# A three-stage decoder layer on one core: value products turned round into four column tiles

## The chip, the cores and the metric

The kernel runs on one core of a Trainium2 chip. The metric is the device time in microseconds (us) of one execution. A core has five engines that run side by side, each with its own instruction queue, and wait for one another through semaphores: TensorE (PE in the profile, its weight loads PEld), VectorE (DVE), ScalarE (ACT), GpSimd (POOL) and SyncE (SP, which here only starts DMAs).

## What is computed

The input x is 32 sequences of 256 tokens with 512 features. Three stages follow one another, each added to its input and each behind a layer norm. All arithmetic is float32.

```
x = x + attn(layernorm(x))            # 16 heads of 32, q = k = v, causal softmax
x = x + xattn(layernorm(x), ctx, ...) # similarity to ctx, two softmaxes, features @ W_qv + b_qv
x = x + ffn(layernorm(x), ...)        # token shift, sigmoid(r) * (relu(k)^2 @ W_v)

def attn(x):                          # per sequence and head
    w = q @ k.T / sqrt(32); w = where(causal, w, min)
    return softmax(w) @ v
```

The change is in `softmax(w) @ v`, and in the order of the work around it.

## The kernel before

Tokens lie on the 128 partitions in two blocks (TT = 2). One pass of the loop, here called a step, works on four sequences at once: sequence p = i + 1 is normalised ("pre"), n = i goes through attention ("att"), m = i - 1 through cross attention ("xa"), l = i - 2 through the feed-forward part ("ffn"). 32 sequences take 34 steps and a bit; the middle ones run in a loop, so every step there issues the same instructions.

Each engine has a hand-written order in its own `step`, and the engines are tied together only by semaphores. PSUM is cut into four banks of scores (`ps_scores`, one for each of the R = 4 heads of a group) and four general banks T0, T1, D0, D1. The profile prints T and D without the number. The table `FILLS` says which results go through a general bank, in which order; from it `claim` (PE waits until the previous content was read), `wait_filled` and `wait_drained` work out their semaphore values.

Attention works by groups g = 0 to 3 of four heads. For one group:

- `score_passes` (L919, L923): PE makes the scores of the four heads, four row tiles of 32 partitions, 256 and then 128 columns per head. The scores are symmetric before the mask, since q = k, so these 384 columns cover the causal half with the keys on the partitions.
- `exp_scores` (L443): ACT takes exp of all 1536 columns into `probs`. It waits until the value products of the group before have read `probs`.
- `mask` (L357): POOL zeroes the upper halves of the diagonal blocks.
- `value_blocks` (L942): PE multiplies. The stationary operand is a 128x128 block of probabilities, the moving one 64 columns: the 32 columns of a head's V and 32 columns of ones that lie behind `xn`. So one product gives the values and, 32 times over, the sum of the probabilities. A group has 12 such products. Each is true float32, which the trace shows as two matmul records, so 24. The result has tokens on the partitions.
- `scale_values` (L669, L671): DVE takes the reciprocal of the sums and multiplies into `x1`.

`xn` is also what `turn("xT", ...)` transposes (L865) for the scores. Most other products (L873) split float32 numbers into a high and a low part of type fp32r and add three passes.

The end of a step and the start of the next matter for the change. PE makes `merged_features(0)` and `(1)` (banks h0 and h1), the transposes of ctx (`cT`), the scores of group 1 of sequence p and the value products of group 0 of p. The next step begins with the transposes of `y`, then the similarity product (24 matmuls into bank T0), the scores of group 2 and the values of group 1, then the k product of the feed-forward part. Meanwhile DVE adds h1 to `x1b` (L707), makes the layer norm statistics of y (L712, L638, L640), the low parts of `cT` (L618), and after POOL's root (L349) the normalised y (L645). From the transposed y, ACT makes `prev` (L480), DVE mixes it with y (L655), ACT and DVE split the result (L417, L625), and that is what the k product takes.

Of the kernel before, what the change touches and what calls it, by code (L numbers as in the profile page):

```python
# [30 lines left out]
P = 128  # L31
# [50 lines left out]
def build(nc, x, ctx_in, w_sim, b_sim, w_qv, b_qv, w_r, w_k, w_v, mu_r, mu_k, out):  # L82
    with ExitStack() as stack:
# [13 lines left out]
        per_row = sb("per_row", [P, P], F32R)  # L97
# [20 lines left out]
        x_res = sb("x_res", [P, TT, D])  # L118
        tmp = [sb(f"tmp{n}", [P, D]) for n in range(2)]
# [26 lines left out]
        var = {n: sb(f"var_{n}", [P, TT]) for n in "xey"}  # L146
        rstd = {n: sb(f"rstd_{n}", [P, TT]) for n in "xey"}
# [174 lines left out]
        def _(pool):  # L322
# [6 lines left out]
            pool.memset(x_res[:, 0, 0:P], 2.0 / P).then_inc(consts_ready, 1)  # L329
# [16 lines left out]
            def root(n, b):  # L346

                pool.wait_ge(var_done[n], b + 1)
                pool.tensor_tensor(rstd[n][:], var[n][:], neg_half[:], ALU.pow).then_inc(rstd_done[n], 1)  # L349
# [65 lines left out]
        def _(act):  # L415
# [43 lines left out]
            def step(i, on):  # L459
# [34 lines left out]
                if "att" in on:  # L494
                    exp_scores(n, 1, "pv0", i - 1)
                if first_step:
# [4 lines left out]
                    copy(per_row[:], x_res[:, 0, 0:P]).then_inc(b_hi, 1)  # L501
# [13 lines left out]
                if "att" in on:  # L515
                    exp_scores(n, 2, "pv1", i)
# [3 lines left out]
                if "ffn" in on:  # L520
# [8 lines left out]
                    split_hi("ka", kaT, l, i, "k")  # L529
                if "xa" in on:  # L530
                    wait_filled(act, "aT", i)
                    copy(aT[0], half(ps[BANK["aT"]][:])).then_inc(aT_hi, 1)
                if "att" in on:
                    exp_scores(n, 3, "pv2", i)
# [10 lines left out]
                if "xa" in on:  # L545
                    psum_hi("hq", hqT, hqT_hi, i)
                    split_hi("eh", ehT, m, i, "hq")
# [34 lines left out]
                if "pre" in on:  # L582
                    if "att" in on:
                        exp_scores(p, 0, "pv3", i)
# [11 lines left out]
        def _(dve):  # L596
# [37 lines left out]
            def layernorm_moments(n, b):  # L634
# [5 lines left out]
                dve.tensor_scalar(var[n][:], moments[n][:, :, 1], EPS, None, ALU.add).then_inc(var_done[n], 1)  # L640
# [22 lines left out]
            def scale_values(n, g):  # L663

                if g == 0:
                    wait(dve, x1b_copied, 16 * n)
                wait_filled(dve, f"pv{g}", n if g else n - 1)
                o = ps[BANK[f"pv{g}"]][:].rearrange("p (t r d) -> p t r d", t=TT, r=R)
                dve.reciprocal(r_den[:, g, :, :], o[:, :, :, HD]).then_inc(den_ready, 1)  # L669
                dve.wait_ge(den_ready, G * n + g + 1)  # L670
                last = dve.tensor_tensor(x1[:, :, g * P:(g + 1) * P].rearrange("p t (r d) -> p t r d", r=R),  # L671
                                         o[:, :, :, 0:HD], r_den[:, g, :, :].unsqueeze(3).to_broadcast([P, TT, R, HD]),
# [3 lines left out]
            def step(i, on):  # L676
# [74 lines left out]
                if "att" in on:  # L751
                    scale_values(n, 1)
# [10 lines left out]
                if "att" in on:  # L763
                    scale_values(n, 2)
                if "ffn" in on:
                    split_lo("ka", kaT, l)
                if "xa" in on:
                    dve.wait_ge(aT_hi, m + 1)
                    dve.tensor_tensor(aT[1], half(ps[BANK["aT"]][:]), aT[0].bitcast(F32), ALU.subtract)\
                        .then_inc(drained[BANK["aT"]], 1)  # L770
                if "xa" in on:
                    wait_filled(dve, "ub", i)
                    dve.tensor_reduce(ub_neg_max[:], ps[BANK["ub"]][:, 0:S], AX.X, ALU.max, negate=True)\
                        .then_inc(ub_max_ready, 1)
                if "pre" in on:
# [9 lines left out]
                if "xa" in on:  # L785
# [16 lines left out]
                    split_lo("eh", ehT, m)  # L802
                if "att" in on:
                    scale_values(n, 3)
                    dve.wait_ge(x_res_loaded, 16 * (n + 1))
                    wait_drained(dve, "pv2", i)
# [4 lines left out]
                if "pre" in on and "att" in on:  # L811
                    wait_filled(dve, "pv3", i)
                    normalise("x", lambda t: xn[:, t, 0:D], lambda t: x_in[:, t, :], p)
                if "att" in on:
# [9 lines left out]
                if "ffn" in on:  # L824
                    gate(0)
                    gate(1)
# [6 lines left out]
                if "att" in on:  # L833
                    if "pre" in on:

                        dve.wait_ge(normed["x"], TT * (p + 1))
                    normalise("e", lambda t: e[:, t, :], lambda t: x1[:, t, :], n)
# [10 lines left out]
                if "xa" in on:  # L848
# [4 lines left out]
                    stats_y(0)  # L853
                    add_features(1)
                    stats_y(1)
                    layernorm_moments("y", m)
                if "att" in on:
                    psum_lo("cT", cT, cT_hi, 2, n, i)
# [4 lines left out]
        def _(pe):  # L863
# [63 lines left out]
            def head(k, h):  # L927

                v = xn[:, k, h * HD:(h + 1) * HD]
                return bass.AP(tensor=v.tensor, offset=v.offset, ap=[list(v.ap[0]), [D - h * HD, 2], [1, HD]])  # L930

            def value_blocks(b, g, i):
# [3 lines left out]
                pe.wait_ge(probs_masked, G * b + g + 1)  # L936
                for t in range(TT):
                    for r in range(R):
                        at = (t * R + r) * 2 * HD
                        for k in range(t + 1):  # L940
                            cols = slice((k + t) * P, (k + t + 1) * P)
                            last = pe.matmul(dst[:, at:at + 2 * HD], probs[:, r, cols], head(k, g * R + r),  # L942
                                             start=k == 0, stop=k == t)
                            if (t, r, k) == (TT - 1, R - 1, t):
                                last.then_inc(filled[BANK[name]], 1)
# [10 lines left out]
            def step(i, on):  # L956
# [27 lines left out]
                if "ffn" in on:  # L984
                    pe.wait_ge(normed["y"], TT * (l + 1))
                    turn("yT", lambda t, c: y[:, t, c * P:(c + 1) * P], i)
                if "xa" in on:
# [3 lines left out]
                    dst = claim("sim", i)  # L991
                    for t in range(TT):
                        for c in range(C):
                            last = product(dst[:, t * S:(t + 1) * S], parts(ewT, ALL, c, slice(t * P, (t + 1) * P)),
                                           parts(cT, ALL, c, ALL), c == 0, c == C - 1)
                    last.then_inc(filled[BANK["sim"]], 1)
# [3 lines left out]
                if "att" in on:  # L1000
                    score_passes(n, 2)
                    value_blocks(n, 1, i)
# [15 lines left out]
                if "att" in on:  # L1018
                    score_passes(n, 3)
                    value_blocks(n, 2, i)  # L1020
# [7 lines left out]
                if "xa" in on:  # L1028
                    broadcast_u()
                if "ffn" in on:  # L1030
# [14 lines left out]
                if "att" in on:  # L1045
                    value_blocks(n, 3, i)
                if "ffn" in on:
                    pe.wait_ge(split["ka"], 2 * (l + 1))
                    weighted("v", kaT, "wvT", 0)
                    weighted("v", kaT, "wvT", 1)  # L1050
                if "xa" in on:
# [4 lines left out]
                    for t in range(TT):  # L1056
                        pe.matmul(claim(f"h{t}", i)[:], per_row[:], b_pair[:], start=True, stop=False)  # L1057
# [21 lines left out]
                if "xa" in on:  # L1079
# [3 lines left out]
                    merged_features(1)  # L1083
                if "att" in on:
                    pe.wait_ge(ctx_loaded, 16 * (n + 1))
                    turn("cT", lambda t, c: ctx_sb[:, t, c * P:(c + 1) * P], i)
# [24 lines left out]
```

## Time and profile before

| | us |
|---|---|
| median of 3 runs | 1963.63 (1963.48 to 1969.58) |
| profiled execution, its own time | 1967.02 |
| its span | 1965.3 |
| PE busy | 1918.6 (98%) |
| DVE busy | 1343.1 (68%) |
| ACT busy | 921.7 (47%) |
| POOL busy | 617.7 (31%) |

The page of the profile gives the busy time of each engine, the span in 40 slices and the chain of work that ended last. A row of the timeline has the start, the time from the start of the first to the end of the last instruction of the row, the engine, the line, the operation, the result and its source, the shape and a count; behind it in brackets idle time and who ended it. Records of matmuls overlap, since they are pipelined: what one of a series costs is the distance between starts, not its own length.

### The profile page before, as it was taken

The numbers are of one execution on the slowest core, as the hardware profiler recorded it, in microseconds if no ns is written. First come the engines' busy times: TensorE is split into PE (matmuls) and PEld (weight loads), VectorE is DVE, ScalarE is ACT, GpSimd is POOL, SyncE is SP. The second block draws the span as 40 slices with busy tenths as digits, with TensorE's granted clock in tenths as the row PEclk, the third lists the DMA queues.
The fourth block names the chain that finished last, engine by engine and source line by source line (L and its number), as shares of the span: only waits on it lengthen the run. The fifth ranks groups of instructions, "written<-read, shape, count | busy, mean of one in ns | idle before, by whom it ended". The sixth has DMA issues, their size and how long they took to land.

```text
span 1965.3 us, 37478 instructions
## 1 busy us (share of the span) xinstructions
PE 1918.6 (98%) x13424; PEld 1710.9 (87%) x13424; DVE 1343.1 (68%) x2867; ACT 921.7 (47%) x1588; POOL 617.7 (31%) x690
## 2 busy tenths in 40 slices
PE   6799999999999999999999999999999999999987
PEld 5788889988889988889988889988889998889976
DVE  3477677677677667677667767667767667777664
ACT  3354444554444554444554444554444554444542
POOL 2332333332333332333333323333223333232321
PEclk7699999999999999999999999999999999999988
DMA  5111101111101111101111101111101111101000
GB/s 203 44 44 43 53 21 50 47 53 43 53 21 53 43 53 43 53 21 53 43 53 43 53 21 53 43 53 43 53 23 51 43 53 43 53 32 43 33 22 22
DMA packets 44085, 92.06 MB, mean 47 GB/s; under 512 B 3488, under 2 KB 3488, under 8 KB 44064
## 3 DMA queue, kind: packets, MB, share of 16 engines
q1 hardware_dynamic: 43744, 91.24, 13.2%
q0 software_dynamic: 320, 0.53, 0.2%
q8 instruction: 14, 0.23, 0.1%
q14 instruction: 7, 0.06, 0.0%
HBM read 58.20 MB, written 16.78 MB: 38 GB/s over the span
## 4 chain that ended last, share of the span: by engine, by line
PE 97%; DVE 1%; ACT 1%; POOL 1%; issue 0%; POOLq 0%; DVEq 0%; ACTq 0%
PE D L873 43%; PE T L873 21%; PE D L942 19%; PE T L865 6%; PE ps_scores L919 4%; PE ps_scores L923 1%; PE D L865 1%; PE D L1057 1%; PE T L964 1%; ACT probs L443 0%; POOL probs L357 0%; DVE y L645 0%; DVE wrT_lo L601 0%; DVE xn L645 0%; POOL area_e L406 0%
## 5 line engine op out<-in xcount | busy, mean ns | idle before, releaser
L942 PE MATMUL D<-xn,probs 128*128 128x64 f32 x3072 | 378.4, 281 | 6.0 <-POOL probs L357 4.7
L942 PEld LDWEIGHTS D<-xn,probs 128*128 128x128 f32 x3072 | 364.4, 197 | 18.3 <-issue 5.7
L357 POOL TENSOR_SCALAR_AFFINE_SELECT probs<-probs 128x512 f32<-128x512 f32 x256 | 156.7, 636 | 338.0 <-ACT probs L443 338.0
L443 ACT ACTIVATE probs<-ps_scores,neg_shift 128x1536 f32<-128x1536 f32 x128 | 196.9, 1538 | 134.8 <-PE D L942 133.8
L417 ACT ACTIVATE area_m<-tmp 128x512 fp32r<-128x512 f32 x128 | 80.9, 632 | 206.6 <-DVE tmp L688 191.2
L406 POOL TENSOR_TENSOR area_e<-tmp,area_e 128x512 fp32r<-128x512 f32 x64 | 81.5, 1298 | 292.4 <-ACT area_e L417 292.4
L873 PE MATMUL D<-wqv_hi,area_x 128*128 128x512 f32 x512 | 168.6, 390 | 0.0
L873 PE MATMUL D<-wrT_hi,area_x 128*128 128x512 f32 x512 | 166.9, 397 | 0.0
L873 PE MATMUL T<-wvT_hi,area_k 128*128 128x512 f32 x512 | 166.5, 396 | 0.0
L873 PE MATMUL D<-wqv_hi,area_e 128*128 128x512 f32 x512 | 166.0, 395 | 0.0
L349 POOL TENSOR_TENSOR rstd_e<-var_e,neg_half 128x2 f32<-128x2 f32 x32 | 35.9, 1122 | 386.3 <-DVE var_e L640 386.3
L417 ACT ACTIVATE area_k<-tmp 128x512 fp32r<-128x512 f32 x128 | 80.6, 630 | 143.6 <-DVE tmp L688 135.9
L688 DVE SCALAR_TENSOR_TENSOR tmp<-wqv,hc 128x512 f32<-128x512 f32 x128 | 142.7, 1155 | 0.1
L707 DVE TENSOR_TENSOR x<-D,x1b 128x512 f32<-128x512 f32 x64 | 44.3, 692 | 122.2 <-PE D L873 122.2
L417 ACT ACTIVATE area_c<-T 128x512 fp32r<-128x512 f32 x96 | 53.8, 595 | 156.9 <-PE T L865 156.9
L364 POOL TENSOR_TENSOR x<-x,y 128x512 f32<-128x512 f32 x64 | 95.0, 1505 | 100.4 <-DVE y L683 100.4
L873 PEld LDWEIGHTS D<-wrT_hi,area_x 128*128 128x128 f32 x512 | 96.1, 188 | 21.5
L873 PEld LDWEIGHTS D<-wqv_hi,area_x 128*128 128x128 f32 x512 | 96.2, 188 | 20.4
L873 PEld LDWEIGHTS T<-wvT_hi,area_k 128*128 128x128 f32 x512 | 96.2, 188 | 19.6
L873 PEld LDWEIGHTS D<-wqv_hi,area_e 128*128 128x128 f32 x512 | 96.2, 188 | 19.2
L669 DVE RECIPROCAL r_den<-D 128x8 f32<-128x8 f32 x128 | 26.4, 206 | 115.5 <-PE D L942 109.6
L873 PE MATMUL T<-area_m,wkT_hi 128*128 128x256 f32 x512 | 99.1, 294 | 4.4 <-DVE area_m L625 2.5
(174 smaller groups left out, 4560.9 us busy)
## 6 DMA issues: line engine op xcount, KB each, us to landing
e<-in_x SPq DMA_DIRECT2D x32, 512.0 KB, 3.9
ctx_sb<-in_ctx SPq DMA_DIRECT2D x32, 512.0 KB, 3.4
x_res<-in_x SPq DMA_DIRECT2D x32, 512.0 KB, 4.7
x1b<-x SPq DMA_DIRECT2D x32, 512.0 KB, 3.3
out<-x SPq DMA_DIRECT2D x64, 256.0 KB, 2.0
wqv<-in_L_xattn_W_qv SPq DMA_DIRECT2D x4, 512.0 KB, 7.4
x1b<-in_L_ffn_W_k SPq DMA_DIRECT2D x1, 512.0 KB, 4.2
y<-in_L_ffn_W_k SPq DMA_DIRECT2D x1, 512.0 KB, 6.3
```

The source lines that it names most:

```text
L349: pool.tensor_tensor(rstd[n][:], var[n][:], neg_half[:], ALU.pow).then_inc(rstd_done[n], 1)
L357: last = pool.affine_select(out=diag, in_=diag, compare_op=ALU.is_ge, fill=0.0, base=0, pattern=[[0, R], [1, P]], channel_multiplier=-1)
L364: pool.tensor_tensor(x2[:, t, :], x2[:, t, :], y[:, t, :], ALU.add).then_inc(out_ready, 1)
L406: pool.tensor_tensor(ewT[1][:, 2 * h:2 * h + 2, :], half(tmp[h][:]), ewT[0][:, 2 * h:2 * h + 2, :].bitcast(F32), ALU.subtract)\
L417: return act.activation(dst, src, ACT.Copy)
L443: act.activation(probs[:], ps_scores[:, :, 0:3 * P], ACT.Exp, bias=neg_shift[:], scale=SCALE)\
L688: dve.scalar_tensor_tensor(tmp[c % 2][:], wqv4[:, c, :], hc[:, c:c + 1], wqv1[:, c, :], ALU.mult, ALU.add).then_inc(f_ready["weff"], 1)
L707: dve.tensor_tensor(x2[:, t, :], ps[BANK[f"h{t}"]][:], x1b[:, t, :], ALU.add)\
L865: return pe.transpose(dst, src, ident[:])
L873: yield pe.matmul(dst, lhs[x], rhs[w], start=start and n == 0, stop=stop and n == 2)
L919: pe.matmul(ps_scores[:, r, 0:S], rows[:, 0:P], rows, start=True, stop=True)
L942: last = pe.matmul(dst[:, at:at + 2 * HD], probs[:, r, cols], head(k, g * R + r), start=k == 0, stop=k == t)
```

## The change

The value products are turned round. In the new `values`, V is the stationary operand, 128 partitions by 32 columns for each head, and the probabilities are moving, 256 and then 128 columns. The four heads of a group write to partitions 0, 32, 64 and 96 of a bank, that is, to four column tiles of the PE array. A second part does the same with the block of ones as stationary operand, which gives the sums. This is 16 float32 products in a group where there were 12. The result has the features on the partitions, in a new fill `pt{g}`. ACT copies it into the new tile `vT` (`keep_values`), PE turns it back with four transposes (`turn_values`) into the old fill `pv{g}`, and DVE scales from there as before, with values and sums in other columns. `exp_scores` now waits for `pt{g}`.

The order changes around it. The similarity product is cut in halves: one half stands first in the step, then the transposes of y, those of group 0, the other half. The group 0 turn and scale of sequence n thus lie in step n, as before, but the others come later than the old values. The transposes of ctx stand between the two merged feature products. DVE scales groups 1 to 3 later, does the gate of ffn (`gate`) earlier, normalises e earlier, and makes the low parts of `cT` before it adds h1. The banks are dealt out anew. `per_row` shrinks to one column that is broadcast, and the variances share a tile.

```diff
 FILLS = {
-    "T0": [("sim", "xa"), ("k0", "ffn"), ("aT", "xa"), ("v0", "ffn"), ("xT0", "pre"), ("eT0", "att"), ("cT0", "att")],
-    "T1": [("yT1", "ffn"), ("ub", "xa"), ("hq0", "xa"), ("v1", "ffn"), ("xT1", "pre"), ("eT1", "att"),
...
-    "D0": [("pv1", "att"), ("k1", "ffn"), ("r1", "ffn"), ("pv3", "att"), ("h0", "xa"), ("pv0", "pre")],
-    "D1": [("yT0", "ffn"), ("pv2", "att"), ("r0", "ffn"), ("hq1", "xa"), ("h1", "xa")],
+    "T0": [("sim", "xa"), ("k0", "ffn"), ("aT", "xa"), ("pt3", "att"), ("pv3", "att"), ("xT0", "pre"), ("eT0", "att"),
+           ("cT0", "att")],
+    "T1": [("yT1", "ffn"), ("pt2", "att"), ("r0", "ffn"), ("hq0", "xa"), ("v1", "ffn"), ("xT1", "pre"), ("eT1", "att"),
...
+    "D0": [("pv0", "att"), ("pt1", "att"), ("k1", "ffn"), ("pv2", "att"), ("hq1", "xa"), ("h0", "xa"), ("pt0", "pre")],
+    "D1": [("yT0", "ffn"), ("pv1", "att"), ("ub", "xa"), ("r1", "ffn"), ("v0", "ffn"), ("h1", "xa")],
...
+            def keep_values(n, g, at):
+
+                wait_filled(act, f"pt{g}", at)
+                if g > 1:
+                    wait_filled(act, f"pv{g - 1}", at)
+                elif g == 0 and (not isinstance(n, int) or n > 0):
+                    wait_filled(act, "pv3", at)
+                copy(vT[:], ps[BANK[f"pt{g}"]][:]).then_inc(drained[BANK[f"pt{g}"]], 1)
...
-            def value_blocks(b, g, i):
+            def values(b, g, i):
+
+                name = f"pt{g}"
+                dst = claim(name, i)
+                pe.wait_ge(probs_masked, G * b + g + 1)
+                for part in range(2):
+                    for k in range(TT):
+                        for r in range(R):
+                            at = D if part else (g * R + r) * HD
+                            last = pe.matmul(dst[r * HD:(r + 1) * HD, part * S + k * P:(part + 1) * S],
+                                             xn[:, k, at:at + HD], probs[:, r, 2 * k * P:(2 + k) * P],
+                                             start=k == 0, stop=k == TT - 1)
+                last.then_inc(filled[BANK[name]], 1)
+
+            def turn_values(n, g, i):
 
                 name = f"pv{g}"
                 dst = claim(name, i)
-                pe.wait_ge(probs_masked, G * b + g + 1)
+                if BANK[f"pt{g}"] != BANK[name]:
+                    wait_drained(pe, f"pt{g}", i)
                 for t in range(TT):
...
+                    for part in range(2):
+                        at = part * S + t * P
+                        last = transpose(dst[:, (2 * t + part) * P:(2 * t + part + 1) * P], vT[:, at:at + P])
+                last.then_inc(filled[BANK[name]], 1)
```

PE, from the scores of group 1 at the end of a step to the k product of the next, before. D and T are the general banks, `y` is what is transposed, `area_c,area_e` the two sides of the similarity product:

```order
L919 MATMUL ps_scores<-xT 128x256 x4
L923 MATMUL ps_scores<-xT 128x128 x4
L942 MATMUL D<-xn,probs 128x64 x12
L232 UNCONDITIONAL_BRANCH
...
L865 MATMUL D<-ident,y 128x128 x4
...
L865 MATMUL T<-ident,y 128x128 x4
...
L873 MATMUL T<-area_c,area_e 128x256 x24
```

The same place of PE after the change:

```order
L941 MATMUL ps_scores<-xT 128x256 x4
L945 MATMUL ps_scores<-xT 128x128 x4
L958 MATMUL D<-probs,xn 32x256 x4
L958 MATMUL D<-probs,xn 32x128 x4
L958 MATMUL D<-probs,xn 32x256 x4
L958 MATMUL D<-probs,xn 32x128 x4
L235 UNCONDITIONAL_BRANCH
...
L895 MATMUL T<-area_c,area_e 128x256 x12
...
L887 MATMUL D<-ident,y 128x128 x4
...
L887 MATMUL T<-ident,y 128x128 x4
...
L887 MATMUL D<-ident,vT 128x128 x4
L895 MATMUL T<-area_c,area_e 128x256 x12
```

Half of the similarity product now stands ahead of the transposes of y, and the turn of group 0 (from `vT`) behind them. The transposes of ctx, which stood ahead of the first row of before, are now further up, between the two merged products.

DVE, the end of a step and the start of the next, before (`x<-D,x1b` adds a bank of features, `area_c<-T,area_c` makes the low parts of `cT`):

```order
L707 TENSOR_TENSOR x<-D,x1b 128x512
L712 BN_STATS stats_y<-x 128x6
L638 BN_AGGR moments_y<-stats_y 128x2 x2
L640 TENSOR_SCALAR var_y<-moments_y 128x2
L618 TENSOR_TENSOR area_c<-T,area_c 128x512 x2
L232 UNCONDITIONAL_BRANCH
...
L645 TENSOR_SCALAR y<-x,moments_y,rstd_y 128x512 x2
```

And after:

```order
L637 TENSOR_TENSOR area_c<-T,area_c 128x512 x2
L726 TENSOR_TENSOR x<-D,x1b 128x512
L731 BN_STATS stats_y<-x 128x6
L657 BN_AGGR moments_y<-stats_y 128x2 x2
L659 TENSOR_SCALAR var<-moments_y 128x2
L235 UNCONDITIONAL_BRANCH
...
L664 TENSOR_SCALAR y<-x,moments_y,rstd 128x512 x2
```

The low parts of `cT` moved from between the variance and the normalising to ahead of the addition of h1.

## Rows read from the trace of the kernel before

**Rows 1.** Page of the profile: busy time of each engine, share of the span, instructions.

```profile
PE 1918.6 (98%) x13424; PEld 1710.9 (87%) x13424; DVE 1343.1 (68%) x2867; ACT 921.7 (47%) x1588; POOL 617.7 (31%) x690
```

**Rows 2.** Page: the chain that ended last, share of the span by engine.

```profile
PE 97%; DVE 1%; ACT 1%; POOL 1%; issue 0%; POOLq 0%; DVEq 0%; ACTq 0%
```

**Rows 3.** Timeline of PE over one step: start, length, line, operation, count.

```profile
1001.84 1.03 PE L865 MATMUL T<-ident,ctx_sb 128*128 128x128 f32 x8
...
1003.67 2.89 PE L942 MATMUL D<-xn,probs 128*128 128x64 f32 x24
1006.40 0.60 PE L865 MATMUL D<-ident,y 128*128 128x128 f32 x4
...
1007.20 3.11 PE L873 MATMUL T<-area_c,area_e 128*128 128x256 f32 x24
1010.23 0.71 PE L919 MATMUL ps_scores<-xT 32*128 32x256 f32 x8
...
1013.80 0.48 PE L873 MATMUL T<-area_m,wkT_hi 128*128 128x256 f32 x2
...
1023.32 0.61 PE L865 MATMUL T<-ident,a 128*128 128x128 f32 x4
1023.76 0.61 PE L964 MATMUL T<-ident,u 128*128 128x128 f32 x4
...
1032.68 2.79 PE L942 MATMUL D<-xn,probs 128*128 128x64 f32 x24
1035.28 0.47 PE L873 MATMUL T<-wvT_hi,area_k 128*128 128x512 f32 x1
1035.60 0.39 PE L873 MATMUL T<-wvT_lo,area_k 128*128 128x512 f32 x1
1035.83 0.63 PE L873 MATMUL T<-wvT_hi,area_k 128*128 128x512 f32 x2
...
1060.55 1.03 PE L865 MATMUL T<-ident,ctx_sb 128*128 128x128 f32 x8
```

**Rows 4.** Timeline in narrow windows: the matmuls and weight loads of one `score_passes`.

```profile
1002.80 0.50 PE L919 MATMUL ps_scores<-xT 32*128 32x256 f32 x4
...
1003.12 0.39 PE L919 MATMUL ps_scores<-xT 32*128 32x256 f32 x4
1003.34 0.40 PE L923 MATMUL ps_scores<-xT 32*128 32x128 f32 x8
...
1002.80 0.31 PEld L919 LDWEIGHTS ps_scores<-xT 32*128 32x128 f32 x8 [0.17 <-issue]
```

**Rows 5.** Page, costliest groups: busy time, mean ns of one, idle before.

```profile
L942 PE MATMUL D<-xn,probs 128*128 128x64 f32 x3072 | 378.4, 281 | 6.0 <-POOL probs L357 4.7
...
L417 ACT ACTIVATE area_c<-T 128x512 fp32r<-128x512 f32 x96 | 53.8, 595 | 156.9 <-PE T L865 156.9
```

**Rows 6.** Timeline of DVE from the last feature bank on.

```profile
1002.04 0.69 DVE L707 TENSOR_TENSOR x<-D,x1b 128x512 f32<-128x512 f32 x1 [1.30 <-PE D L873]
...
1003.90 0.17 DVE L640 TENSOR_SCALAR var_y<-moments_y 128x2 f32<-128x2 f32 x1
1003.97 1.28 DVE L618 TENSOR_TENSOR area_c<-T,area_c 128x512 fp32r<-128x512 f32 x2
1005.17 1.00 DVE L645 TENSOR_SCALAR y<-x,moments_y,rstd_y 128x512 f32<-128x512 f32 x2
...
1006.84 0.42 DVE L671 TENSOR_TENSOR x<-D,r_den 128x256 f32<-128x256 f32 x1
...
1009.00 0.88 DVE L655 SCALAR_TENSOR_TENSOR tmp<-D,mu_k_col,prev 128x256 f32<-128x256 f32 x2 [1.73 <-ACT prev L480]
...
1011.17 2.00 DVE L625 TENSOR_TENSOR area_m<-tmp,area_m 128x512 fp32r<-128x512 f32 x2
```

**Rows 7.** Timeline of POOL: the root of y's variances.

```profile
1004.15 0.70 POOL L349 TENSOR_TENSOR rstd_y<-var_y,neg_half 128x2 f32<-128x2 f32 x1 [2.56 <-DVE var_y L640]
```

**Rows 8.** Timeline of ACT: exp behind the value products of group 0.

```profile
1006.60 1.54 ACT L443 ACTIVATE probs<-ps_scores,neg_shift 128x1536 f32<-128x1536 f32 x1 [2.00 <-PE D L942]
```

More of the change, by code:

```diff
@@ L96, in build @@
         b_pair = sb("b_pair", [P, D], F32R)
-        per_row = sb("per_row", [P, P], F32R)
+        per_row = sb("per_row", [P, 1], F32R)
         w2_col = sb("w2_col", [P, C])
@@ L500, in step @@
                     copy(b_pair[:], x1[:, 0, :]).then_inc(b_hi, 1)
-                    copy(per_row[:], x_res[:, 0, 0:P]).then_inc(b_hi, 1)
+                    copy(per_row[:], x_res[:, 0, 0:1]).then_inc(b_hi, 1)
                 if "ffn" in on:
@@ L774, in step @@
                         .then_inc(ub_max_ready, 1)
+                    dve.wait_ge(aT_hi, m + 1)
+                    dve.tensor_tensor(aT[1], half(ps[BANK["aT"]][:]), aT[0].bitcast(F32), ALU.subtract)\
+                        .then_inc(drained[BANK["aT"]], 1)
+                if "att" in on:
+                    scale_values(n, 2)
                 if "pre" in on:
@@ L983, in step, with similarity @@
                 first_step = isinstance(i, int) and i == 0
-                if "ffn" in on:
-                    pe.wait_ge(normed["y"], TT * (l + 1))
-                    turn("yT", lambda t, c: y[:, t, c * P:(c + 1) * P], i)
+                def similarity(t):
+                    dst = ps[BANK["sim"]]
+                    for c in range(C):
+                        last = product(dst[:, t * S:(t + 1) * S], parts(ewT, ALL, c, slice(t * P, (t + 1) * P)),
+                                       parts(cT, ALL, c, ALL), c == 0, c == C - 1)
+                        if (t, c) == (TT - 1, C - 1):
+                            last.then_inc(filled[BANK["sim"]], 1)
                 if "xa" in on:
@@ L990, in step @@
                     wait_drained(pe, "cT1", i - 1)
[L991 to L996, printed above, removed]
+                    similarity(0)
+                if "ffn" in on:
+                    pe.wait_ge(normed["y"], TT * (l + 1))
+                    turn("yT", lambda t, c: y[:, t, c * P:(c + 1) * P], i)
+                if "att" in on:
+                    turn_values(n, 0, i)
+                if "xa" in on:
+                    similarity(1)
                 if first_step:
@@ L1001, in step @@
                     score_passes(n, 2)
-                    value_blocks(n, 1, i)
+                    values(n, 1, i)
                 if first_step:
@@ L1018, in step @@
                 if "att" in on:
+                    turn_values(n, 1, i)
                     score_passes(n, 3)
-                    value_blocks(n, 2, i)
+                    values(n, 2, i)
                 if "xa" in on:
@@ L1029, in step @@
                     broadcast_u()
+                if "att" in on:
+                    turn_values(n, 2, i)
                 if "ffn" in on:
@@ L1045, in step @@
                 if "att" in on:
-                    value_blocks(n, 3, i)
+                    values(n, 3, i)
                 if "ffn" in on:
@@ L1049, in step @@
                     weighted("v", kaT, "wvT", 0)
+                if "att" in on:
+                    turn_values(n, 3, i)
+                if "ffn" in on:
                     weighted("v", kaT, "wvT", 1)
@@ L1056, in step @@
                     for t in range(TT):
-                        pe.matmul(claim(f"h{t}", i)[:], per_row[:], b_pair[:], start=True, stop=False)
+                        pe.matmul(claim(f"h{t}", i)[:], per_row[:].to_broadcast([P, P]), b_pair[:], start=True, stop=False)
                         features(t, hqT, lambda c: parts(wqv2, ALL, c, ALL), False)
@@ L1086, in step @@
                     turn("cT", lambda t, c: ctx_sb[:, t, c * P:(c + 1) * P], i)
+                if "xa" in on:
+                    merged_features(1)
                 if "pre" in on:
                     score_passes(p, 1)
-                    value_blocks(p, 0, i)
+                    values(p, 0, i)
             steps(pe, step)
```

75 lines of the change are left out of this document (35 added, 40 removed).

## The prediction, made before the changed kernel ran

> **What bounds the kernel now.** I read the busy times first [rows 1]: PE is busy for 98% of the span, the next engine for 68%. A busy PE can still be one that only waits with a long record, so I went on to the chain that ended last [rows 2]: 97% of it is PE. Then the timeline of PE over one step [rows 3]. A step takes 1060.55 - 1001.84 = 58.71 us, and in it each group of instructions starts where the one before runs out. So what PE saves in a step is saved in the span, until another engine's result comes too late. 32 steps of 58.71 us are 1879 of the 1965.3 us of the span; the rest is filling and emptying.
>
> The value products of a group are 24 records in 1006.40 - 1003.67 = 2.73 us, or 0.114 us each, though each only moves 64 columns. A transpose, with 128 moving columns, costs the same 0.11 (four from 1023.32 to 1023.76, 0.44) [rows 3]. So the value products don't pay for their moving columns but for their weights, a 128x128 block for each record. The change takes that away: its stationary operands are 32 columns wide, and the probabilities move.
>
> **Value products.** Three groups a step stand behind scores and take 2.73 us each; the fourth, between two other products, takes 1035.28 - 1032.68 = 2.60 [rows 3]. Together 3 x 2.73 + 2.60 = 10.79 us.
>
> The new products have no row in this trace, since nothing here uses column tiles. The nearest rows are the scores, four row tiles with the same moving widths (256 and 128 columns), the same float32 with two records a product, and the same order of heads [rows 4]. Four records start together at 1002.80, the next four at 1003.12, then the narrow ones at 1003.34, and the value products at 1003.67. So four tiles do run at once: the second four of 256 columns take 0.22, the narrow eight 0.11 for each four and 0.11 more to leave the tiling, and the first four 0.10 more, for weights that nothing hid. One part of `values` is thus 2 x 0.22 + 2 x 0.11 = 0.66 if the column tiles run together like the row tiles. Two parts are 1.32. Add about 0.13 for leaving the mode and for the first, short weights: 1.45, and 1.55 for group 3, which also enters from the full array. Sum: 3 x 1.45 + 1.55 = 5.90.
>
> The bounds: with all overheads of the scores on each part (0.87 twice, and 0.11 more) a group takes 1.85; with no change of mode paid beyond the streams it is 1.35. If the four tiles don't run together at all, the records queue: eight products of 256 and eight of 128 columns are 16 records at 0.22 and 16 at 0.11, 5.28 us. I take 1.45, because the scores differ only in the direction of the tiles.
>
> The Trainium skill bears on this (TensorE: Matmul & The Clock Gate, "Measured speedup vs the span model"): three column tiles were measured at 2.38 times one, within some 5 ns of row tiling, and four row tiles at 3.07 times. By 3.07 a group's 5.28 us would become an estimate of 1.72, 0.27 above mine, and the time, with three groups that pay it, some 26 us above my forecast.
>
> **Turning back.** Four transposes a group, at 0.44 [rows 3]: 4 x 0.44 = 1.76 us a step. ACT's copy of the bank takes 0.595 [rows 5], four a step, 76 us in all on an engine that is at 47%. It isn't on the path where PE has other work between `values` and `turn_values`, and the order gives it some: half a similarity product and the transposes of y for group 0, the whole k product for group 1, a v product for group 3. Only group 2 has little, four transposes of a and two float32 products of u, together 0.9 us [rows 3] against 0.2 + 0.6 for the copy. Should ACT be busy there, PE waits for it and so do the turn and the r product behind it; I put 0.1 on that, bounds 0 and 0.4.
>
> **The order.** Between float32 and fp32r products PE loses a little: the first fp32r product behind the values of group 3 takes 1035.60 - 1035.28 = 0.32, the next 1035.83 - 1035.60 = 0.23 [rows 3]. The change adds three such borders (similarity in halves, ctx between the merged products, turn 3 between the v products): 0.27 us. The smaller `per_row`, the shared variances and the other columns of the scaling change no count of work on PE, nor a shape on DVE: nothing.
>
> Gross saving of a step: 10.79 - 5.90 - 1.76 - 0.27 = 2.86 us.
>
> **What comes late next.** The transposes of y wait for the normalised y, and that for the last feature bank. Before, the bank is done when the transposes of ctx start, 1001.84; DVE adds it at 1002.04, has the variances at 1003.90, POOL's root runs from 1004.15 to 1004.85, DVE normalises from 1005.17 to 1006.17 (the low parts of `cT` stand between), and PE starts on y at 1006.40 [rows 3, 6, 7]. That is 4.56 us, of which only some 0.1 or 0.2 is slack. After, DVE has no `cT` in between and can start about 1004.95, so the chain is 4.34. But PE has less to do in it: ctx has moved ahead, scores 0.87 (1002.80 to 1003.67), values 1.45, half a similarity product 3.03 / 2 = 1.51 and its border 0.09 make 3.92. PE waits 0.42 us in each step, where before it had work.
>
> Behind it the next chain: before, y's transposes start at 1006.40 and the low half that k needs is done at 1011.17 + 2.00 = 1013.17, while k starts at 1013.80 [rows 3, 6]. After, PE needs only 0.80 + 0.44 + 1.60 + 0.87 + 1.45 = 5.16 us from y to k. DVE scales group 0 first, which can't start before 0.80 + 0.44 + 0.2 = 1.44 and takes 0.66 (from the release at 1006.60 to 1007.26 [rows 6, 8]). From the mix to the split it takes 1011.17 - 1009.00 = 2.17, so the split starts at 4.27 and its halves end at 5.3 and 6.3, at the pace of that row, when k starts at 5.16 and wants the second half six products (0.72) later. POOL works beside that row and will be done by then, so I expect it faster; I put 0.1 on this, bounds 0 and 0.5.
>
> **Sum.** 2.86 - 0.42 - 0.1 - 0.1 = 2.24 us a step, 72 us for the 32 steps: span 1965.3 to 1894, the profiled execution's own time 1967.02 to 1895, and the median of the runs, 3.4 us lower than that execution, 1963.6 - 71.7 = 1892.
>
> **The forecast's own range.** At 1.85 a group three groups cost 1.2 more, the fourth is absorbed by the wait for y: saving 1.04, 1930. At 1.35 and no small waits: 3.26 gross, of which the longer wait for y takes 0.52, 2.74, 1876; if y's chain turns out shorter as well, 3.2 and 1861.
>
> **Rivals.**
>
> 1. Weights of column tiles are not hidden. Every column tile takes in all 128 partitions, so a load for the next tile may have to wait for products in flight, where eight weight loads of the scores ran within 0.31 us beside the products [rows 4]. Each of the eight fours of records of a group would then pay the 0.10 of the first one in the scores: 1.45 + 0.8 = 2.25, with the turn 2.69, what a group costs now. The borders and small waits remain, 0.5 us a step: 1963.6 + 16 = 1980, slower. It decides from 0.7 us of unhidden loads a group on. For it speaks that no row shows column tiles; against it that in the value products of before loads run beside products on all rows, at 0.114 a record. The rule behind it stands in the Trainium skill (TensorE: Matmul & The Clock Gate, "The mechanism"): weight loads overlap products in flight only when the row group differs. The trace of before disagrees for the full array, where they do overlap.
>
> 2. The column tiles don't run together, or two at a time, because four streams of 128 partitions are asked for at once, where the scores together read 128. Two at a time: 2.64 + 0.13 + 0.44 = 3.21 a group, 0.5 more than now, with 0.5 of borders 2.5 us a step: 2044. One at a time: 5.28 + 0.57 = 5.85, 3.2 more a group: 2380.
>
> 3. The products run as forecast, but the chains behind y take more: DVE at 68% and ACT at 47% serve the same work in less time, and a late scaling or copy delays the next claim of a bank. At 1.1 us a step lost beyond the sum: 1.1 saved, 1928; up to 1950.
>
> **Chances.** The forecast 0.74, rival 3 beyond the forecast's own range 0.08, rival 1 0.08, rival 2 0.07, no difference for other reasons 0.03. The range 1868 to 1942 holds 0.72 of the first and 0.07 of the third. Two times of this kernel can be told apart from 0.3% on, 6 us. Faster by more: 0.82. Within it: 0.04. Slower: 0.14.
>
> **What would show it.** In the timeline of the new kernel: four records of L958 that start within some 20 ns and sets that follow at 0.22 and 0.11 (rival 2 is out), the first row of `values` to the first of what follows 1.45 us (rival 1: 2.2), four transposes of `vT` in 0.44, a gap of some 0.4 us ahead of the transposes of y with DVE y as the releaser, a step of 56.5 us, and PE below 98%. A step near 58 with sets at 0.22 would be rival 3, and the row with the largest wait on PE would name its place. The forecast is wrong if records of different heads start one behind the other.

## The result, and the profile after

The changed kernel takes 1887.3 us (median of 4 runs, 1886.5 to 1888.7) against 1964.9 (4 runs), ratio 0.9602, 95% interval 0.9584 to 0.9620: 77.6 us faster, where 72 were forecast. Its profiled execution has a span of 1885.4 us.

The page of the changed kernel answers [rows 1] and [rows 5]. PE has 1536 more matmul records and is still busy for 101 us less. DVE runs the same 2867 instructions and is busy for 39 us more; single groups moved either way (the low parts of `area_k`, L625 before and L644 after, take 1541 ns each where they took 698). ACT has its 128 copies on top. Both engines stay well below PE's 96%.

```profile
PE 1817.3 (96%) x14960; PEld 1518.6 (81%) x14960; DVE 1381.7 (73%) x2867; ACT 984.4 (52%) x1716; POOL 631.2 (33%) x690
```

The timeline of PE over a step, as [rows 3]:

```profile
1008.35 1.03 PE L887 MATMUL T<-ident,ctx_sb 128*128 128x128 f32 x8
...
1012.05 0.71 PE L941 MATMUL ps_scores<-xT 32*128 32x256 f32 x8
1012.59 0.40 PE L945 MATMUL ps_scores<-xT 32*128 32x128 f32 x8
1012.92 1.51 PE L958 MATMUL D<-probs,xn 128*32 128x256 f32 x32
1014.36 1.70 PE L895 MATMUL T<-area_c,area_e 128*128 128x256 f32 x12
1016.15 0.65 PE L887 MATMUL D<-ident,y 128*128 128x128 f32 x4
...
1017.07 0.60 PE L887 MATMUL D<-ident,vT 128*128 128x128 f32 x4
1017.43 1.67 PE L895 MATMUL T<-area_c,area_e 128*128 128x256 f32 x12
1019.03 0.71 PE L941 MATMUL ps_scores<-xT 32*128 32x256 f32 x8
...
1019.89 1.51 PE L958 MATMUL D<-probs,xn 128*32 128x256 f32 x32
1021.80 0.50 PE L895 MATMUL T<-area_m,wkT_hi 128*128 128x256 f32 x2 [0.40 <-DVE area_m L644]
...
1027.65 0.60 PE L887 MATMUL D<-ident,vT 128*128 128x128 f32 x4
1028.18 0.71 PE L941 MATMUL ps_scores<-xT 32*128 32x256 f32 x8
...
1040.31 1.51 PE L958 MATMUL T<-probs,xn 128*32 128x256 f32 x32
1041.75 0.50 PE L895 MATMUL D<-wvT_hi,area_k 128*128 128x512 f32 x1
...
1064.83 1.03 PE L887 MATMUL T<-ident,ctx_sb 128*128 128x128 f32 x8
```

A step is 1064.83 - 1008.35 = 56.48 us; 56.47 was forecast (58.71 - 2.24). The 32 records of a group of values take 1014.36 - 1012.92 = 1.44 us. The two places to watch are where nothing fills PE: between 1014.36 and 1016.15, and between 1019.89 and 1021.80.

Two narrow windows of PE in the first of these groups, one just behind its start and one at 1013.39, which holds the second set and the third:

```profile
1012.92 0.42 PE L958 MATMUL D<-probs,xn 128*32 128x256 f32 x4
1013.16 0.51 PE L958 MATMUL D<-probs,xn 128*32 128x256 f32 x8
```

Four records start together, as in [rows 4], and the next set follows at 1013.16. The four column tiles run at once. (A group has eight such sets; the third has 128 columns a record.) PE's weight loads in the same place are 32 loads within 1.24 us, beside the products, so they are hidden, with the trace's one gap behind them:

```profile
1012.92 1.24 PEld L958 LDWEIGHTS D<-probs,xn 128*32 128x32 f32 x32
1014.35 0.19 PEld L895 LDWEIGHTS T<-area_c,area_e 128*128 128x128 f32 x1 [0.20 <-issue]
```

### The profile page after: what moved, and what is told of

Its sections match the earlier page's. It is cut to its first block and busy times, and to the rows that moved or that the text cites. A ratio compares the mean times of both kernels' runs of the same rounds, so it can differ in the third digit from the quotient of the medians.

```text
span 1885.4 us, 40953 instructions
## 1 busy us (share of the span) xinstructions
PE 1817.3 (96%) x14960; PEld 1518.6 (81%) x14960; DVE 1381.7 (73%) x2867; ACT 984.4 (52%) x1716; POOL 631.2 (33%) x690
## 5 line engine op out<-in xcount | busy, mean ns | idle before, releaser
L352 POOL TENSOR_TENSOR rstd<-var,neg_half 128x2 f32<-128x2 f32 x96 | 81.8, 852 | 612.2 <-DVE var L659 612.1
L895 PE MATMUL T<-area_c,area_e 128*128 128x256 f32 x768 | 109.0, 292 | 0.0
L712 DVE TENSOR_TENSOR area_m<-tmp,area_m 128x512 fp32r<-128x512 f32 x64 | 103.2, 1649 | 1.3
L895 PEld LDWEIGHTS T<-area_c,area_e 128*128 128x128 f32 x768 | 96.8, 192 | 6.2 <-issue 6.1
L958 PE MATMUL T<-probs,xn 128*32 128x256 f32 (+1 forms) x2048 | 99.0, 335 | 2.3 <-POOL probs L360 2.3
L895 PEld LDWEIGHTS T<-area_m,wkT_hi 128*128 128x128 f32 x512 | 81.1, 195 | 24.9 <-DVE area_m L644 19.2
L895 PE MATMUL D<-wqv_lo,area_e 128*128 128x512 f32 x256 | 100.1, 391 | 0.0
L895 PE MATMUL D<-wqv_lo,area_x 128*128 128x512 f32 x256 | 99.8, 390 | 0.0
L958 PE MATMUL D<-probs,xn 128*32 128x256 f32 (+1 forms) x2048 | 96.5, 329 | 3.4 <-DVE x L690 1.9
L644 DVE TENSOR_TENSOR area_k<-tmp,area_k 128x512 fp32r<-128x512 f32 x64 | 96.3, 1541 | 0.2
```

The lines of the kernel that those rows point to most:

```text
L352: pool.tensor_tensor(rstd[n], var[n], neg_half[:], ALU.pow).then_inc(rstd_done[n], 1)
L644: dve.tensor_tensor(dst[1][:, 2 * h:2 * h + 2, :], half(tmp[h][:]), dst[0][:, 2 * h:2 * h + 2, :].bitcast(F32), ALU.subtract)\
L712: dve.tensor_tensor(weff[c][1][:, 0, :], tmp[c % 2][:], weff[c][0][:, 0, :].bitcast(F32), ALU.subtract).then_inc(split["weff"], 1)
L895: yield pe.matmul(dst, lhs[x], rhs[w], start=start and n == 0, stop=stop and n == 2)
L958: last = pe.matmul(dst[r * HD:(r + 1) * HD, part * S + k * P:(part + 1) * S], xn[:, k, at:at + HD], probs[:, r, 2 * k * P:(2 + k) * P], st ...
```

## The experiments

The experiments come in three batches, each on one chip and with runs of the kernel before among its own (medians 1964.7, 1966.9 and 1966.1). A ratio is that of a kernel's time to the kernel before in the same batch.

**Do neighbouring products have to belong to different tiles?** The heads are taken one at a time:

```diff
-                for part in range(2):
-                    for k in range(TT):
-                        for r in range(R):
+                for r in range(R):
+                    for part in range(2):
+                        for k in range(TT):
```

> The changed kernel with the products of a group issued head by head (all 4 of a head, so 8 records of one column tile in a row) in place of the 4 heads in turn. If tiles run together only because neighbouring records belong to different tiles, the records of a head queue behind one another: 16 records at 0.22 and 16 at 0.11, 5.3 us and some 0.1 more a group against 1.44 in the changed kernel. Less the two waits of a step that this covers (0.17 ahead of y, 0.47 ahead of k), 4.0 x 4 - 0.6 = 15.3 us a step, 32 steps: about 2377 us. Rival: PE looks ahead and finds other tiles by itself; then the time stays at 1887.

Measured: 2121.0 us, ratio 1.0792 (1.0774 to 1.0811). The second kernel takes them two by two:

```diff
+                for part, pair_of, k in [(a, b, c) for b in range(2) for a in range(2) for c in range(TT)]:
+                    for r in (2 * pair_of, 2 * pair_of + 1):
```

> The changed kernel with the heads of a group taken two by two: neighbouring products alternate between two column tiles only. If neighbours decide, a group takes 2.64 + 0.13 = 2.77 us, 1.33 more than now, 5.3 - 0.6 = 4.7 us a step: about 2037 us. If PE pairs tiles from further off, between 1887 and that. This is also the price that the rival of two tiles at a time named (2044).

Measured: 1945.4 us, ratio 0.9899 (0.9882 to 0.9916). The timelines of PE show a group at 3.46 us head by head and at 2.11 two by two:

```profile
1016.86 3.53 PE L958 MATMUL D<-probs,xn 128*32 128x256 f32 x32
1020.32 0.39 PE L895 MATMUL T<-area_c,area_e 128*128 128x256 f32 x1
```

```profile
1003.06 2.18 PE L957 MATMUL T<-probs,xn 128*32 128x256 f32 x32
1005.17 0.66 PE L887 MATMUL T<-ident,a 128*128 128x128 f32 x4
```

My figures for both, 5.4 and 2.77, were too high: PE does run tiles together that are not neighbours in the program. A narrow window head by head, just behind the start:

```profile
1016.86 0.40 PE L958 MATMUL D<-probs,xn 128*32 128x256 f32 x1
```

At first there is one record where the changed kernel has four. The starts of the single records in this trace show the second head's first record 5 ns behind the fifth of the first head (0.68 us into the group), and so on from head to head. A head has eight records, so each head's second half runs beside the next one's first half, and the group is five halves of 0.68 long, 3.4. Here another tile begins once four records of the one before it, its first two products, have run. Whether the first four hold the rest back, or the last four are set aside so that the program can go on, these runs can't tell, since a head has just eight. The kernel two by two fits the same reading: the first pair's first half runs alone, its second half beside the next pair's first, so for a third of the group four tiles are at work, and the group is three halves long and not four. For this reason it doesn't price my rival of two tiles at a time, a limit that would hold in any order; that one is refuted by the changed kernel's four records that start together. The order of issue alone is worth 234 us here, since heads in the innermost loop take 1887 us and heads outermost 2121.

**Does the new order save anything by itself?** The kernel before, with the value products as they were:

```diff
+                    similarity(0)
+                if "ffn" in on:
+                    pe.wait_ge(normed["y"], TT * (l + 1))
+                    turn("yT", lambda t, c: y[:, t, c * P:(c + 1) * P], i)
+                if "xa" in on:
+                    similarity(1)
...
                     merged_features(0)
-                    merged_features(1)
...
                     turn("cT", lambda t, c: ctx_sb[:, t, c * P:(c + 1) * P], i)
+                if "xa" in on:
+                    merged_features(1)
```

> The kernel before, with only the new order at the step's border: half of the similarity product ahead of the transposes of y, the transposes of ctx between the merged products, the low parts of cT ahead of h1 on DVE. The value products stay as before. My theory: PE is filled without a gap before, so the order has nothing to give, and costs two borders between float32 and fp32r products, 2 x 0.09 x 32 = 6 us: 1971 (ratio 1.003). Rival: the order itself saves something, because y came only just in time: under 1960.

Measured: 1967.8 us (12 runs), ratio 1.0009 (0.9998 to 1.0020). No gain. Its step grew by 0.06 us, so two borders between float32 and fp32r cost 0.03 each and not 0.09. So the gain needs the turned products. That the new order feeds them is shown further down for the place of the similarity product; the later scaling, the earlier gate, the banks and the smaller tiles were not tried by themselves.

**What does k wait for?** The trace of the changed kernel names DVE's split (`area_m` L644) at 1021.80. The rows of DVE and ACT there, DVE first:

```profile
1019.86 0.68 DVE L755 TENSOR_REDUCE neg_max<-T 128x2 f32<-128x512 f32 x1
1020.46 1.28 DVE L644 TENSOR_TENSOR area_m<-tmp,area_m 128x512 fp32r<-128x512 f32 x2
```

```profile
1021.10 0.47 ACT L497 ACTIVATE a<-T,neg_max 128x256 f32<-128x256 f32 x1
1021.46 0.20 ACT L497 ACTIVATION_READ_ACCUMULATOR a<-T,neg_max 128x1 f32 x1
```

The first half of the split, all that k's first products need, is done 0.66 us before 1021.80 (it starts at 1020.46, and its own record is 0.68 long). The sums of ACT's second exp are read until 1021.66, and with that the bank T0 is free, into which k writes. Both ends are near, so I shortened the exps alone:

```diff
-                    act.activation(a[:, t, :], ps[BANK["sim"]][:, t * S:(t + 1) * S], ACT.Exp,
+                    act.activation(a[:, t, 0:1], ps[BANK["sim"]][:, t * S:t * S + 1], ACT.Exp,
```

> The changed kernel with the two exps of the similarity (ACT, 256 columns each) made over 1 column, so the softmax of the cross attention is left out in all but its first column. It asks what k waits for in the changed kernel (0.47 us a step, from 1021.33 to 1021.80 in its trace). Theory: for the bank T0, which ACT's second exp gives free; the two exps then end some 0.4 earlier, and k starts 0.4 earlier: 31 x 0.4 = 12 us less than 1887, about 1875. Rival, as the trace names it: for the split of the mixed y on DVE (area_m); that isn't moved, so 1887.

Measured: 1871.7 us, ratio 0.9521 (0.9505 to 0.9537), against 0.9602 for the changed kernel. A step is 56.04, 0.44 less, and k stands close behind the values, at 1.48 us. The last row is DVE's split:

```profile
1011.66 1.51 PE L958 MATMUL D<-probs,xn 128*32 128x256 f32 x32
1013.14 0.50 PE L895 MATMUL T<-area_m,wkT_hi 128*128 128x256 f32 x2
...
1012.22 1.28 DVE L644 TENSOR_TENSOR area_m<-tmp,area_m 128x512 fp32r<-128x512 f32 x2
```

The split stands where it stood, 0.56 us behind the start of the values (0.57 before), and k now starts 0.36 us before it ends. So the bank was what k waited for; the name in the trace was of the operation that happened to end last. (The kernel leaves out most of the softmax over the similarity, so its time is no rival to the others.)

**Do both chains bind, the one to y and the one to the free bank?** Two kernels shift PE's work over them, and a third takes some of it away. `sim_behind` and `sim_ahead` put both halves of the similarity product on one side of the transposes of y:

```diff
                     wait_drained(pe, "cT1", i - 1)
-                    similarity(0)
...
                     turn_values(n, 0, i)
                 if "xa" in on:
+                    similarity(0)
                     similarity(1)
```

```diff
                     wait_drained(pe, "cT1", i - 1)
                     similarity(0)
+                    similarity(1)
...
                     turn_values(n, 0, i)
-                if "xa" in on:
-                    similarity(1)
```

> The changed kernel with both halves of the similarity product behind the transposes of y and the turn of group 0. Theory: y is ready 4.10 us after the last merged product whatever PE does, and PE has only 0.87 + 1.44 = 2.31 before it, so it waits 1.8 us; from y to k it then has 6.6 us, and the chain behind y, 5.7 to 6.4, hides. Step: +1.62 (half a product less ahead of y) - 0.47 - 0.05 = +1.1, about 1922. Rival: the wait is in PE's order of waits and not in the chain, then 1887.

> The changed kernel with both halves of the similarity product ahead of the transposes of y. Theory: PE has 5.4 us from the last merged product to y and waits for nothing there (4.10 needed), but from y to the free bank T0 it takes 5.6 us as before, and PE has 3.5 of work there: 5.4 + 5.6 = 11.0 against 9.8 now, +1.2 a step: about 1924. If the two chains don't add up as I think (the maximum could be taken earlier only if DVE's order allowed it, and it doesn't), it stays at 1887.

Measured: 1933.3 us (ratio 0.9833, 0.9816 to 0.9849) and 1932.7 (0.9825, 0.9808 to 0.9841). Where y is turned in sim_behind, and where k starts in sim_ahead:

```profile
1036.18 1.51 PE L958 MATMUL D<-probs,xn 128*32 128x256 f32 x32
1039.60 0.89 PE L887 MATMUL D<-ident,y 128*128 128x128 f32 x4 [1.92 <-DVE y L664]
```

```profile
1044.42 1.51 PE L958 MATMUL D<-probs,xn 128*32 128x256 f32 x32
1047.75 0.50 PE L895 MATMUL T<-area_m,wkT_hi 128*128 128x256 f32 x2 [1.82 <-DVE area_m L644]
```

Most steps are 57.6 long in both, 1.1 to 1.2 more than 56.48, as expected. So both chains bind. What I had not expected is a step of 59.1 to 59.3 among every three to five (in sim_behind from the ninth on), six times in the one and eight times in the other kernel, which makes up another 10 to 12 us. There the clock isn't whole; the row of y above, whose transposes take 0.89 and not 0.66, is from such a step. Stretches of sim_behind around such a wait (busy times, then the granted clock, as a share of 2.4 GHz):

```profile
568.00:573.00 5.00, 5.00 (x60) 3.76 (x61) 3.74 (x9) 2.17 (x4) 1.85 (x3) 1.00 0.01 6
573.00:578.00 5.00, 3.08 (x26) 2.81 (x19) 1.30 (x4) 3.71 (x6) 2.99 (x4) 0.77 0.87 309
```

```profile
575.50:579.50 4.00, 4.00 (x23) 4.00 (x22) 1.64 (x5) 1.91 (x6) 3.69 (x4) 0.57 0.45 173
579.50:620.00 40.50, 40.50 (x333) 34.35 (x333) 32.71 (x67) 18.64 (x34) 11.41 (x12) 1.00 0.07 26
```

PE idles for 1.92 us, up to 575.29, then works, mostly at the lower of its two levels (1.2 GHz): 0.57 on the mean of those 4 us, 1.00 before and behind. All steps of the loop have this wait, and most of them keep the full clock; what picks the long ones no run shows. The changed kernel's waits of 0.25 and 0.47 show nothing of the kind, nor do those of the next kernel.

The third kernel leaves out the products with ones and the turning of their result, so its attention isn't normalised:

```diff
-                for part in range(2):
+                for part in range(1):
```

(The same edit stands in `values` and in `turn_values`; ACT copies half a bank.)

> The changed kernel without the products with the block of ones and without the turning of their result; the scaling takes a value in place of the sum, so the attention isn't normalised. It removes 0.66 us of streams and 0.22 of transposes a group, 3.5 us a step in all. Theory: what lies between the last merged product and y (0.66) and between y and k (0.66 + 0.18) is taken up by the two chains, which are full; left are 2 x 0.66 + 3 x 0.22 = 1.98 us a step, 63 us: about 1824. Rival: PE alone bounds the step: 3.5 x 32 = 112 us less, 1775.

Measured: 1827.9 us, ratio 0.9297 (0.9282 to 0.9313). A step is 54.66, 1.82 less, where 1.98 was expected and PE alone would give 3.5. Both waits grow, to 0.75 and 1.05 by its timeline, as two full chains would have it:

```profile
1035.77 0.65 PE L887 MATMUL D<-ident,y 128*128 128x128 f32 x4 [0.75 <-DVE y L664]
...
1041.21 0.50 PE L895 MATMUL T<-area_m,wkT_hi 128*128 128x256 f32 x2 [1.05 <-DVE area_m L644]
```

**A version that beats both.** The turn of group 0 needs nothing of y, and ACT's copy for it is there early. So it can fill the wait for y:

```diff
+                if "att" in on:
+                    turn_values(n, 0, i)
                 if "ffn" in on:
                     pe.wait_ge(normed["y"], TT * (l + 1))
                     turn("yT", lambda t, c: y[:, t, c * P:(c + 1) * P], i)
-                if "att" in on:
-                    turn_values(n, 0, i)
```

> The changed kernel with the four transposes that turn group 0 back ahead of the transposes of y, not behind. They are ready by then (ACT's copy ends 0.6 us earlier), and PE waits 0.17 us for y at that place. DVE can then scale group 0 before it is given the transposed y, so the chain of mix, maximum and exp behind it starts 0.3 to 0.4 earlier, and k, which waits 0.47 for the end of that chain, with it. Theory: 0.4 to 0.5 us a step less, 13 to 16 us: about 1873. Rival: the transposes of y come 0.25 later and everything behind them too, so no gain or up to 8 us slower.

Measured: 1876.6 us, ratio 0.9550 (0.9536 to 0.9564). The gain is 11 us and not 13 to 16: the wait for y is gone, but k still waits, since `prev` on ACT follows the transposes of y, and these come 0.18 us later in the step. In its timeline the bank's releaser now has its right name:

```profile
1009.27 1.70 PE L895 MATMUL T<-area_c,area_e 128*128 128x256 f32 x12
1010.81 0.60 PE L887 MATMUL D<-ident,vT 128*128 128x128 f32 x4
1011.25 0.60 PE L887 MATMUL D<-ident,y 128*128 128x128 f32 x4
...
1016.37 0.49 PE L895 MATMUL T<-area_m,wkT_hi 128*128 128x256 f32 x2 [0.36 <-ACT a L497]
```

The last batch compares three kernels on one chip: the changed one, this one (turn0_again), and this one with a finer cut of the similarity product (sim_nine), which is shown here:

```diff
-                    similarity(0)
+                    similarity(0, range(C - 1))         # 9 matmuls
...
+                    similarity(0, range(C - 1, C))      # 3, behind the transposes of y
                     similarity(1)
```

> The changed kernel itself once more, on the chip and in the rounds of the next two: 1887, to compare them with. Theory of the fill: its first step in the loop is again some 43 us where the kernel before has 58, since the clock is granted in full earlier; a rival, chance of one execution, would give another length.

> The changed kernel with the turn of group 0 ahead of the transposes of y, again: 1876 to 1877, 0.35 us a step under the changed kernel. PE still waits 0.43 a step for the bank T0 ahead of k.

> The same, and of the first half of the similarity product only 9 of 12 matmuls ahead of y, 3 behind it. y is ready 0.18 us before PE comes to it, so the transposes of y and the whole chain behind them can start 0.18 earlier, and the bank T0 is free that much earlier, which k waits for. Theory: 0.18 x 31 = 6 us under turn0_again, about 1871. Rival: the maximum over the similarity or another step of DVE sets the end of that chain, or the cut of a run of products costs as much: the same time as turn0_again or more.

Measured, with 5 runs each: the changed kernel 1887.4 (ratio 0.9591, 0.9578 to 0.9604), the turn first 1876.3 (0.9535, 0.9522 to 0.9548), nine matmuls 1872.6 (0.9521, 0.9508 to 0.9534). The steps are 56.48, 56.13 and 55.99. The last is the fastest kernel that computes everything, 14.8 us under the changed one. Its lead over turn0_again, 3.8 us, is less than the 6 expected and the two intervals overlap; the step lengths, which lie within 0.03 of one another in a trace, tell them apart. In its trace neither wait is left: from 120 to 1780 us PE is busy for 1659.7 of 1660 us.

## Why the prediction was right, point by point

**The value products.** Forecast 1.45 a group, measured 1.44, on the argument that column tiles run together as row tiles do. Group 3 has the same 1.44 (1041.75 - 1040.31), not 1.55: entering from the full array is not dearer. The estimate of 1.72 by the figure of the Trainium skill (TensorE: Matmul & The Clock Gate, "Measured speedup vs the span model") was too high. Rival 1 is out: the loads lie beside the products, though every tile takes in all rows. Rival 2 is out: four records start together. The old cost had a slip: the group ahead of k took 1013.80 - 1011.10 = 2.70, not 2.73, so the four groups were 10.76 and not 10.79.

**Turning back.** Forecast 0.44 each. Groups 0 and 1 take 1017.43 - 1017.07 = 0.36 and 1028.18 - 1027.65 = 0.53 (the latter with the change to row tiles); together the four are some 1.6 us and not 1.76. No wait for ACT's copy of group 2 shows: the 0.1 for it was too much.

**Borders.** Forecast 0.27. The products and transposes around the insertions take about 0.46 more in the sum over the step, of which the v products are the largest piece: 1044.65 - 1041.75 = 2.90 and then 2.81, for 5.57 in one run before. order_alone, where two borders cost 0.06 together, speaks against the borders of ctx and the similarity product. The rest I can't assign; the forecast's 0.09 for a border is not what these runs show.

**The wait for y.** Forecast 0.42, measured 0.25: y's transposes start at 1016.15, and the half product ahead of them ends at 1014.36 + 1.54 = 1015.90, with the length that it has in turn0_first (1009.27 to 1010.81). The chain from the last merged product (1012.05) is 4.10 and not 4.34.

**The wait for k.** This is the one step of the prediction that failed. I put 0.1 on it, with bounds 0 and 0.5, and named the split. It is 1021.80 - (1019.89 + 1.44) = 0.47, and what ends last is the bank. I had followed the data that k reads and not the bank that it writes, though the table of fills says that k0 comes after the similarity. short_exps shows it. The split itself came out faster than my rows had it, as I had expected: 1.28 long where it was 2.00. Rival 3 is out: the two waits are 0.72 us together, and the sum had 0.62 for waits.

So the sum, 2.24 us a step, was met to 0.01 by luck, since errors cancelled: values and turns 0.3 cheaper, the wait for y 0.17 shorter and that for the copy 0.1, the wait for k 0.37 longer, borders and what else 0.2 dearer.

**The 6 us beyond.** 32 steps of 2.23 us are 71.4; the spans differ by 79.9. The first step of the loop holds the rest. The transposes of ctx in its timeline, before:

```profile
63.10 1.97 PE L865 MATMUL T<-ident,ctx_sb 128*128 128x128 f32 x8
120.99 1.04 PE L865 MATMUL T<-ident,ctx_sb 128*128 128x128 f32 x8
```

and after:

```profile
61.61 1.97 PE L887 MATMUL T<-ident,ctx_sb 128*128 128x128 f32 x8
104.78 1.04 PE L887 MATMUL T<-ident,ctx_sb 128*128 128x128 f32 x8
```

57.9 against 43.2 us. Of the 14.7, 2.2 are a usual step's and 2.9 come from where ctx stands in the step. The remaining 9.6, somewhat more than the 8.5 that are left (start and end of the program take the difference back), go with another clock. Stretches of before, then of after:

```profile
70.00:80.00 10.00, 10.00 (x74) 9.72 (x73) 2.14 (x7) 2.56 (x5) 3.70 (x4) 0.73 0.01 2
80.00:90.00 10.00, 8.26 (x51) 7.78 (x50) 1.26 (x4) 1.79 (x2) 4.89 (x6) 0.62 0.17 51
90.00:100.00 10.00, 7.88 (x51) 7.47 (x50) 7.79 (x22) 4.58 (x8) 1.91 (x3) 0.70 0.01 2
```

```profile
70.00:80.00 10.00, 7.93 (x123) 6.14 (x121) 3.27 (x10) 4.29 (x9) 7.79 (x10) 1.00 0.00 1
80.00:90.00 10.00, 7.72 (x72) 6.23 (x71) 9.44 (x27) 4.86 (x8) 2.73 (x4) 1.00 0.17 54
90.00:100.00 10.00, 10.00 (x49) 8.28 (x48) 9.73 (x20) 3.27 (x6) 1.16 (x1) 1.00 0.01 2
```

The kernel before is granted 0.73, 0.62 and 0.70 there, the changed one 1.00. What is missing from 1.00 comes to 9.5 us over the 30, an estimate of the most that the lower clock can have cost. order_alone, with the old products, has 0.76, 0.58 and 0.56 and a first step of 57.7; after_again has 1.00 three times and 44.5. The other traces with new products lie at 0.83 or more from 70 us on and at 1.00 from 90 on; not all are whole at once (sim_behind 0.87 and 0.96, head_by_head 0.83 from 70 to 80). So it isn't the chance of one execution, and it doesn't go with the order at the step's border. It goes with the new value products or with what else changed beside them; which, and why, no run shows. I had taken the fill to gain like the other steps.

## What to carry to other kernels

Where a product's moving side is narrower than its weights, try to turn it round into column tiles: here it paid even with a copy and transposes behind it (2.70 us became 1.44 + 0.4). Let the innermost loop go over the tiles: of the 78 us, two tiles in turn kept 19, and one tile after the other lost 156. When the bounding engine gets faster, list each chain that ran beside it with its length, and for every consumer look at the buffer that it writes as well as at the data that it reads. Then fill the new waits with work that depends on neither chain.

## What the hardware did that I had not expected

- With eight records of one tile in a row, the next tile began with the fifth (3.46 us a group head by head, where strict order would take 5.3 by the lengths of the streams).
- A wait of 1.92 us of PE in each step of 57.6 (1.82 in sim_ahead) is followed, in some of the steps, by a stretch at the lower clock level, which costs 1.5 to 1.6 us; the waits of 0.75 and 1.05 us in the steps of no_sums were never followed by one.
- In the fill the clock was granted in full earlier in the changed kernel (1.00 from 70 us on) than before (0.73, 0.62 and 0.70 from 70 to 100 us). Why is open.
